# Attention numerator on 64x64 tiles and taps of two depthwise convolutions moved

## The diff under test

- Attention: the query product writes tiles of 64 columns, so that bank j holds channel half j, with the two token halves on the two partition halves. ScalarE's first exponential step and VectorE's query step become two operations of 384 columns each. The denominator uses two matrices (one for each channel half), and the numerator becomes eight matmuls on 64x64 tiles. The rotation table is fetched in that layout, by four transfers a block instead of one.
- lepe taps 1 and 2: instead of adding to an SBUF tile ahead of the sum, VectorE adds them in place to PSUM banks 4 and 5 after the convolution.
- cpe2 taps 1 and 2: VectorE makes them in its chain; ScalarE's two products and GpSimd's two additions are gone, and the chain uses one tile a parity.
- The lags and the order of the attention's stages change on every engine, and TensorE's part of it is written out without a loop.

```diff
@@ top
-TERM_TAPS = (1, 2)
-VECTOR_TAPS = (3, 4, 5, 6)
-CHAIN = 1 + len(TERM_TAPS) + len(VECTOR_TAPS)
+VECTOR_TAPS = (1, 2, 3, 4, 5, 6)
+CHAIN = 1 + len(VECTOR_TAPS)
-def pipelined(eng, count, stages):
+def pipelined(eng, count, stages, unrolled=False):
...
-    pairs = (count - 1 - start) // 2
+    pairs = 0 if unrolled else (count - 1 - start) // 2
@@ SyncE
-                    sp.dma_start(R[3][:, 2 * p * BLK:(2 * p + 2) * BLK],
-                                 t["tab_ch"][ds(b, 1), :, :].rearrange("a p n -> (a p) n")).then_inc(f2_tab[p], 16)
+                    table = t["tab_ch"][ds(b, 1), :, :].rearrange("a (j c) (w s n) -> (a c) w s j n", j=2, w=2, s=2)
+                    for w in range(2):
+                        for s in range(2):
+                            sp.dma_start(region_tile(3, 2 * p + w)[CM * s:CM * s + CM, :].rearrange("p (j n) -> p j n", j=2),
+                                         table[:, w, s]).then_inc(f2_tab[p], 16)
@@ GpSimd
-                pipelined(g, NB, [(3, ta), (1, turned)])
-
-                taps = [add_term("cpe2", tap) for tap in TERM_TAPS]
-                pipelined(g, NB, [(0, tap) for tap in taps])
+                pipelined(g, NB, [(2, turned), (3, ta)])
@@ ScalarE
-                    a.activation(halves(region_tile(3, 8 + p)), pair(0), ACT.Relu, scale=-1.0, bias=col("q_nb"))\
-                        .then_inc(f2_min, 1)
+                    for j in range(2):
+                        last = a.activation(region_tile(3, 8 + p)[:, HC * j:HC * (j + 1)], psum[:, j, 0:HC], ACT.Relu,
+                                            scale=-1.0, bias=col("q_nb", j))
+                    last.then_inc(f2_min, 1)
...
-                pipelined(a, NB, [(0, query_exp), (1, reciprocal), (1, lepe_centre)])
+                pipelined(a, NB, [(3, lepe_centre), (0, query_exp), (1, reciprocal)])
...
-                tap, first, second = terms("cpe2", 1, 0, f2_t2, g_t)
-                mlp = [(4, gelu(0)), tap, (6, sign), (4, gelu(1)), first, second, (4, gelu(2)), (3, g_root),
+                mlp = [(4, gelu(0)), (0, first_tap), (6, sign), (4, gelu(1)), (4, gelu(2)), (3, g_root),
@@ TensorE
-                    product(0, [(w_q, image_rows(0, b))]).then_inc(f2_q, 1)
+                    for j in range(2):
+                        for s in range(2):
+                            last = pe.matmul(psum[CM * s:CM * s + CM, j, 0:HC], w_q[:, CM * j:CM * j + CM],
+                                             image_rows(0, b)(s), start=True, stop=True)
+                    last.then_inc(f2_q, 1)
...
-                    product(2, [(kmean, static(tile(p)))]).then_inc(f2_den, 1)
+                    for j in range(2):
+                        last = pe.matmul(psum[:, 2 + j, 0:HC], kmean[j][:, :], static(tile(p))(j), start=True, stop=True)
+                    last.then_inc(f2_den, 1)
...
-                    for s in range(2):
-                        pe.matmul(psum[:, 4 + s, 0:HC], kv[:, :], static(region_tile(3, 4 + p))(s), start=True, stop=False)
-                        last = pe.matmul(psum[:, 4 + s, 0:HC], kv_rot[:, :], static(region_tile(3, 6 + p))(s), start=False,
-                                         stop=False)
+                    pe.sem_inc(shift_begun, 1)
+                    for which, weights in enumerate((kv, kv_rot)):
+                        for j in range(2):
+                            for s in range(2):
+                                half = slice(CM * s, CM * s + CM)
+                                last = pe.matmul(psum[CM * j:CM * j + CM, 4 + s, 0:HC], weights[half, CM * j:CM * j + CM],
+                                                 static(region_tile(3, 4 + 2 * which + p)[half])(j), start=(which == 0),
+                                                 stop=False)
                     last.then_inc(f2_num, 1)
...
-                pipelined(pe, NB, [(0, query), (1, denominator), (2, attend), (3, project), (2, convolve)])
+                pipelined(pe, NB, [(3, attend), (3, convolve), (4, project), (0, query), (1, denominator)], unrolled=True)
@@ VectorE
+                def bank_tap(n):
+
+                    def stage(b, p):
+                        if n == 1:
+                            v.wait_ge(f2_conv, done(i, b))
+                        else:
+                            v.wait_ge(side_taps, sided(i, "lepe", b, 1))
+                        v.scalar_tensor_tensor(out=rows_of(pair(4)),
+                                               in0=prow(0, b, *TAPS[n]).rearrange("p (a r) w -> p a r w", a=2),
+                                               scalar=tap_weight("lepe", TAPS[n]), in1=rows_of(pair(4)),
+                                               op0=ALU.mult, op1=ALU.add).then_inc(side_taps, 1)
+                    return stage
...
-                    v.scalar_tensor_tensor(out=halves(tile(p)), in0=pair(0), scalar=col("q_b1"),
-                                           in1=halves(region_tile(3, 8 + p)), op0=ALU.add, op1=ALU.max).then_inc(f2_phi, 1)
+                    for j in range(2):
+                        half = slice(HC * j, HC * (j + 1))
+                        last = v.scalar_tensor_tensor(out=tile(p)[:, half], in0=psum[:, j, 0:HC], scalar=col("q_b1", j),
+                                                      in1=region_tile(3, 8 + p)[:, half], op0=ALU.add, op1=ALU.max)
+                    last.then_inc(f2_phi, 1)
...
-                pipelined(v, NB, [(2, left), (2, right), (0, query_phi), (1, weigh), (3, residual2), (2, add_taps)])
+                pipelined(v, NB, [(1, query_phi), (2, weigh), (3, bank_tap(1)), (3, bank_tap(2)), (3, add_taps),
+                                  (4, residual2)])
...
-                mlp = [(1, taps[0]), (1, taps[1]), (5, x3), (1, taps[2]), (1, taps[3]), (1, tap_7), (1, tap_8),
-                       (3, g_normalise)]
+                taps = [(1, chain_tap(v, i, "cpe2", tap, 1, chain_tile)) for tap in VECTOR_TAPS]
+                mlp = taps[:2] + [(5, x3)] + taps[2:] + [(1, tap_7), (1, tap_8), (3, g_normalise)]
```

More of the change, by code:

```diff
@@ L45 @@
 CHIP_COLS = ["fc1_o", "mag_s", "mag_o", "mag_ns", "mag_no", "ph_s", "ph_o", "ph_ns", "ph_no", "nalpha", "xz_b",
-             "in_o", "act_o", "q_b1", "q_nb", "w3_s", "spare", "zero", "one", "eps", "tiny", "Dsum", "root", "root2"]
+             "in_o", "act_o", "q_bs", "q_b1", "q_nb", "w3_s", "spare", "zero", "one", "eps", "tiny", "Dsum", "root", "root2"]
 def tap_column(tap):
     return 3 * (tap[0] + 1) + tap[1] + 1
-def pipelined(eng, count, stages):
+def pipelined(eng, count, stages, unrolled=False):
     deepest = max(lag for lag, _ in stages)
@@ L238, in build @@
         kbias = mat("kbias")
-        kv, kv_rot, kmean = mat("kv"), mat("kv_rot"), mat("kmean")
+        kv, kv_rot = mat("kv"), mat("kv_rot")
+        kmean = [mat(f"kmean{j}") for j in range(2)]
         fc1 = mat("fc1", 4 * P)
@@ L250, in sided @@
             return i * (6 * NB) + (b * 2 + (convs.index(conv) * 2 * NB + taps))
-        def termed(i, b):
-            return i * NB + (b + 1)
-        groups = {"fc1_b": 4, "taps": 36, "l1taps": 6, "l1_D": 4, "fc1_o": 4}
+        groups = {"fc1_b": 4, "taps": 36, "l1taps": 6, "l1_D": 4, "fc1_o": 4, "q_bs": 4, "q_b1": 2, "q_nb": 2}
         at, width = {}, 0
@@ L278, in chain_tap, with chain_tile @@
             return stage
-        def chain_tile(conv, n, p):
-            return region_tile(0, 2 * n + p)
+        def chain_tile(p):
+            return region_tile(0, p)
         block_signals = []
@@ L395, in build @@
         borders = sem("borders")
-        term_done = {n: sem(f"term_done{n}") for n in TERM_TAPS}
         tap_done = [sem(f"tap_done{n}") for n in range(CHAIN)]
@@ L407, in credit @@
             for n, s in enumerate(tap_done):
-                if owner == ("a" if n == 0 else "g" if n in TERM_TAPS else "v"):
+                if owner == ("a" if n == 0 else "v"):
                     eng.sem_inc(s, CREDIT)
@@ L452, in build @@
         ]
+        for j in range(2):
+            for s in range(2):
+                loads.append((cols[CM * s:CM * s + CM, at["q_bs"] + 2 * j:at["q_bs"] + 2 * j + 2],
+                              t["cols"][CM * j:CM * j + CM, at["q_b"]:at["q_b"] + 2]))
         for conv in shifted:
@@ L716, in middle @@
                 pipelined(g, NB, [(0, gate)])
[L718 to L724, removed]
                 all_done(g, i, d_mm)
@@ L746, in turned @@
                     g.wait_ge(f2_phiz, done(i, b))
-                    g.wait_ge(f2_tab[p], landed(i, b, p))
+                    g.wait_ge(f2_tab[p], i * (32 * NB) + (b * 32 + (64 - 32 * p)))
                     g.wait_ge(f2_num, done(i, b - 2))
@@ L870, in middle, with first_tap @@
                 norm_run = [(0, turned), (2, root), (1, squares)]
[L872 to L899, removed]
+                def first_tap(b, p):
+                    a.wait_ge(g_t, done(i, b - 2))
+                    a.wait_ge(f2_t2, done(i, following(b)))
```

(43 more changed lines are left out.)

## The computation

```python
# tokens n = 96*96, channels c = 128, 8 heads of 16 channels
q = elu(x @ qk_w[:, :c] + qk_b[:c]) + 1
kmean = k.mean(axis=tokens)
z = 1 / (einsum('nhd,hd->nh', q, kmean) + 1e-6)
kv = einsum('nhd,nhe->hde', rope(k), v) / n
out = einsum('nhd,hde->nhe', rope(q), kv) * z
ta = out + dwconv3x3(v, lepe_w, lepe_b)                    # "lepe"
t = shortcut + (ta * act_res) @ outproj_w + outproj_b
t = t + dwconv3x3(t, cpe2_w, cpe2_b)                       # "cpe2"
t = t + gelu(layernorm(t) @ fc1_w + fc1_b) @ fc2_w + fc2_b
```

## The kernel as it stood

| | before |
|---|---|
| median of 3 runs | 3672.01 us |
| profiled execution | 3667.39 us |
| span of the profile | 3665.6 us |
| TensorE matmul busy | 2985.8 us (81%) |
| VectorE busy | 2420.4 us (66%) |
| ScalarE busy | 2283.3 us (62%) |
| GpSimd busy | 970.9 us (26%) |
| chain that ended last, by engine | PE 55%, DVE 20%, issue 10%, ACT 9%, DMA 3% |

### One profiled run, no edit

The page is one execution under the profiler, slowest core; times in us unless marked ns, Lnnn a source line. Parts: engine busy times, 40 slices in busy tenths (PEclk is TensorE's granted clock), DMA queues, the critical chain, the costliest instruction groups (busy, mean ns, idle before and its releaser), DMA issues.

```text
span 3665.6 us, 54188 instructions
## 1 busy us (share of the span) xinstructions
PE 2985.8 (81%) x17884; PEld 1609.4 (44%) x17884; DVE 2420.4 (66%) x2565; ACT 2283.3 (62%) x2585; POOL 970.9 (26%) x564
## 2 busy tenths in 40 slices
PE   3788876969988877778998888686989988769699
PEld 2444335435544434434554443443555444354355
DVE  5677557875559647687465965768736686577771
ACT  2787545467679645447777874643857876454484
POOL 0035003631005401462101530245300152025430
PEclk9999998979999999889999999987999999989799
DMA  2001473500200257440020044652002005555101
GB/s 69 15 1 40 120 206 113 155 9 0 71 25 0 58 138 205 122 112 9 0 95 1 0 116 126 185 145 62 9 18 78 0 0 151 142 168 138 37 0 52
DMA packets 137265, 274.30 MB, mean 75 GB/s; under 512 B 17219, under 2 KB 93702, under 8 KB 137094
## 3 DMA queue, kind: packets, MB, share of 16 engines
q1 hardware_dynamic: 137094, 272.01, 26.8%
HBM read 194.07 MB, written 77.88 MB: 74 GB/s over the span
## 4 chain that ended last, share of the span: by engine, by line
PE 55%; DVE 20%; issue 10%; ACT 9%; DMA 3%; POOL 1%; DVEq 1%; SPq 1%; ACTq 0%; POOLq 0%
PE psum L1052 31%; PE psum L1313 5%; PE psum L1072 5%; DVE work L1491 5%; PE psum L1103 3%; PE psum L1120 3%; DVE region L1592 2%; DVE psum L1482 2%; DVE region L276 2%; DVE work L1476 2%; PE psum L1123 2%; DMA work<-scratch_dwc 2%; PE psum L1271 2%; PE psum L1272 2%; DVE region L1536 1%
## 5 line engine op out<-in xcount | busy, mean ns | idle before, releaser
L1546 DVE SCALAR_TENSOR_TENSOR work<-region,cols,work 128x768 f32<-128x768 f32 x288 | 397.9, 1382 | 16.1 <-DVE work L1546 8.0
L698 POOL TENSOR_TENSOR work<-work,region 128x768 f32<-128x768 f32 x96 | 174.4, 1816 | 503.9 <-DVE work L1476 503.9
L722 POOL TENSOR_TENSOR region<-region 128x768 f32<-128x768 f32 x96 | 204.8, 2136 | 375.5 <-ACT region L897 369.7
L1052 PE MATMUL psum<-region,m_cen 128*128 128x384 f32 (+1 forms) x384 | 162.8, 550 | 172.2 <-DVE region L1660 64.0
L1052 PE MATMUL psum<-region,m_fc 128*128 128x384 f32 (+1 forms) x768 | 283.2, 492 | 10.5 <-ACT work L1004 10.5
L1313 PE MATMUL psum<-work,m_fc 128*128 128x384 f32 x768 | 282.7, 492 | 0.0
L1052 PE MATMUL psum<-work,m_avg 128*128 128x384 f32 x576 | 226.9, 519 | 15.1 <-ACT work L859 7.2
L276 DVE SCALAR_TENSOR_TENSOR region<-region,cols 128x768 f32<-128x768 f32 x192 | 223.8, 1166 | 22.3 <-POOL region L722 10.6
L1004 ACT ACTIVATE work<-psum,cols 128x768 f32<-128x768 f32 x192 | 172.9, 900 | 89.5 <-PE psum L1052 87.4
L1052 PEld LDWEIGHTS psum<-region,m_fc 128*128 128x128 f32 x768 | 144.4, 192 | 121.1 <-ACT work L1004 36.6
L1313 PEld LDWEIGHTS psum<-work,m_fc 128*128 128x128 f32 x768 | 142.1, 190 | 112.5 <-DVE region L1664 22.2
(11 more groups left out here) (233 smaller groups left out, 7360.5 us busy)
## 6 DMA issues: line engine op xcount, KB each, us to landing
work<-scratch_cpe SPq DMA_DIRECT2D x192, 196.0 KB, 4.0
work<-scratch_dwc SPq DMA_DIRECT2D x192, 196.0 KB, 4.1
work<-scratch_lepe SPq DMA_DIRECT2D x192, 196.0 KB, 3.8
region<-in_tab_ch SPq DMA_DIRECT2D x48, 768.0 KB, 5.5
region<-in_x SPq DMA_DIRECT2D x48, 384.0 KB, 3.3
region<-in_tab_tok SPq DMA_DIRECT2D x48, 384.0 KB, 3.3
out<-work SPq DMA_DIRECT2D x48, 384.0 KB, 2.3
scratch_cpe<-region SPq DMA_DIRECT2D x44, 392.0 KB, 4.3
```

Of the source, the lines that this page charges most:

```text
L698: g.tensor_tensor(tile(2 + p), tile(p), flat(2, sweep_block(sweep, b)), ALU.mult).then_inc(c["du"], 1)
L722: g.tensor_tensor(chain_tile(conv, n, p), chain_tile(conv, n - 1, p), chain_tile(conv, n, p), ALU.add).then_inc(tap_done[n], 1)
L1052: last = pe.matmul(psum[:, bank + s, 0:HC], weights[:, :], moving(s), start=(n == 0), stop=(n == len(terms) - 1))
L1546: v.scalar_tensor_tensor(out=by_row(tile(acc + p)), in0=prow(k, b, *TAPS[n]), scalar=tap_weight(conv, TAPS[n]), in1=by_row(tile(acc + p)), ...
```

## Forecast, written ahead of the run

TensorE was taken to bound the attention and later MLP blocks. Gains of 14 (attention), 5.5 (MLP start) and 1 us (later MLP blocks), 20.5 an image, times four give 82 us: 3672 becomes 3590, range 3540 to 3640.

## Timing with the edit

New time over old: 0.984, so faster.

The changed kernel took 3612.33 us (median of 4 runs, 3608.61 to 3617.99) beside 3669.35 us for the kernel before (4 runs). The ratio is 0.984, 95% interval 0.9817 to 0.9863: 57 us or 1.6% faster, where 82 us had been forecast. The forecast of 3590 us is 22 us too low; its range of 3540 to 3640 holds the time.

A forecast was written before the change was run, and what follows sets the result against it.

The forecast's parts named there:

- TensorE paces the attention, period 8.75 us: Attention stage: TensorE sets the pace, convolutions of successive blocks 8.75 us apart, its products leaving hardly a gap.
- The numerator falls by 1.3 us: Attention, TensorE: eight products on four 64x64 tiles, four at a time, take 1.35 us instead of 2.67.
- The period falls to 7.45 us: Attention: the block period falls from 8.75 to about 7.45 us, the new loop of about 6.7 us staying hidden.
- 12 periods gain in full, less 2 us for the extra lag: Attention: 12 blocks times 1.3 us, less about 2 us for the extra stage of lag, give 14 us an image.
- The taps in PSUM keep VectorE out of the way: Attention, VectorE: side taps moved into the bank behind the convolution take about 1.05 us each, instead of up to 2.33.
- The MLP's start gains 5.5 us an image: MLP stage: without GpSimd's additions, three blocks of taps need 24.7 us and start about 3 us earlier, 5.5 us an image.
- Its later blocks gain 1 us: MLP stage, later blocks: paced by TensorE, they gain perhaps 1 us an image.
- The feared way to a slower kernel: Attention: half-width query tiles not side by side, bank's loop past 9 us; about 3680 us; slower 0.07, the same 0.06.

## Afterwards

### Why the prediction was right in its direction and too high in its gain

**What made the kernel 57 us faster.** TensorE paces the attention stage with five products a block, and one of them, the numerator, now runs on four 64x64 tiles; besides, the taps at the start of the MLP stage begin earlier and run undisturbed. With the cpe2 taps alone moved, the kernel took 3650.0 us, 20 less than before. With everything changed except that the numerator stays at full width (one run; it leaves out the separation of the token halves, at the same size of the other work) it took 3678.6, and the tiles brought that to 3612.3. So the steps are -20 (cpe2), +29 (the attention's new layout, lags and taps without its tiles) and -66 (the tiles).

**TensorE paces the attention, period 8.75 us: right.** Five products fill the step in both traces, and in each variant the period followed TensorE's products: 7.62 us with the query back at full width, 7.77 with the projection moved beside the denominator, 7.97 in the changed kernel and 9.10 with the numerator at full width.

**The numerator falls by 1.3 us: right for its matmuls, not for the chain.** It was expected to fall from 2.67 us to 1.35. The 2.67 was read from a block that lasted 8.83 us; in a block of 8.75 us the numerator took 2.58. On the chain it fell to 1.45, by 1.13 us, because it now has a change of tile shape of its own.

**The period falls to 7.45 us: the step that failed.** It fell to 7.97. The prediction took the other products over at their old price and left out what it costs to change the shape of the tiles. A product on the same tile shape as the one ahead takes 1.29 us; behind another shape, 1.45 (query and numerator) to 1.49 (projection and denominator). The change put five such transitions into a block instead of two: three more at 0.16 to 0.20 us each are the missing 0.5 us. With the projection moved beside the denominator (four transitions) the period was 7.77 us, with the query back on 128x128 tiles instead (three transitions; it leaves out the division into channel halves, at the same amounts of work) 7.62, while the number of groups and waits stayed the same. The kernel before had shown it: query and denominator there take 2.78 us behind the convolution, not 2.58.

One sum fits five traces. Matmuls of one shape start 0.32 us apart, also where two, four or eight of them start together on part tiles (1.29 us for a product of four such steps; the convolution has six, a full-width numerator eight). The kernel before has 26 steps and two changes in its 8.75 us, the changed kernel 22 and five in 7.97, and the variants 22 and four in 7.77, 22 and three in 7.62, 26 and four in 9.10. What is left for each change is 0.17 to 0.18 us in every one of them. With 22 steps and still two changes the period would have been about 7.45 us (an estimate from these numbers), which is the forecast. The part tiles themselves are not slower: the extra time stands at the change, where the starts are 0.41 to 0.46 us apart, and in the step behind it, with 0.35 to 0.43.

The Trainium skill's page "TensorEngine Tiling (Array Packing)", section "Key Properties", says: "Changing tiling mode (not just tile) drains the TensorE". The trace agrees that a change costs time: 0.16 to 0.20 us for each, nothing between neighbours of one shape.

**12 periods gain in full, less 2 us for the extra lag: off, in the kernel's favour.** At the measured period this sum gives 12 times 0.78 less 2, or 7.4 us an image; the attention gained 11.7, near the forecast 14. That is in part luck, two errors against each other. The stretch ahead of the first product with the gate, GpSimd's last operation of a block, did not grow (29.9 to 29.2 us). And three of the eleven steps, the first and the last two, in which some products are absent, fell from 25.5 us together to 21.2, or 7.05 each. They are paced by the loop of numerator, convolution, two taps in PSUM and sum. It had been put at 6.7 us and took 7.05; in the other eight steps it was hidden, as expected.

**The taps in PSUM keep VectorE out of the way: harmless, and hardly needed.** They fell from 2.19 us to 1.02, but with the taps put back in SBUF the kernel took 3611.1 us, the same. VectorE had room for one slow tap, and only one of the two was slow.

**The MLP's start gains 5.5 us an image: right.** From the last of these products with the gate to the first normalisation, 34.9 us fell to 29.7; three blocks of taps took 24.9 us instead of 27.3, and started 2.9 us sooner after that product. **Its later blocks gain 1 us: wrong.** Twelve normalisations span 154 us before and after, though GpSimd's additions and two of ScalarE's products are gone.

**The feared way to a slower kernel did not come.** The half-width query tiles ran side by side (1.45 us for the product, the change of shape included), and the loop through the PSUM banks stayed at 7.05 us, far from 9.

**The rest.** Of the 23 us between the forecast gain of 82 and the 59 by which the span fell, the attention is 9, the MLP's start and its later blocks 6, and parts that these stretches don't cover 8. Of these 8 us, 2.6 are the start: four small loads of the query's bias stand ahead of the others (5 issues in 3.07 us), and VectorE's first wait ends at 24.54 us instead of 21.91. The other 5 or so is not explained; repeated times of one kernel lie 6 to 21 us apart.

### What to carry to other kernels

When products of several tile shapes alternate on a busy TensorE, count the changes of shape as well as the columns: here each cost 0.16 to 0.20 us, a seventh of a 1.29 us product. Put products of one shape next to each other (here the period fell from 7.97 to 7.77 us by that, though the time did not show it), and before laying out a small product on part tiles ask whether its neighbours then lose more. A slow operation on a neighbouring engine is worth removing only as far as it overruns the step of the engine that paces.

### What the runs showed of the hardware

- A change of TensorE's tile shape cost 0.16 to 0.20 us here, between tiles of 64x64, 64x32, 128x64 and 128x128 in the orders that were run; between neighbours of one shape there was no such gap, even with a semaphore wait between them (denominator and projection, 2.78 us together behind another shape).
- Four 64x64 matmuls run side by side: the numerator's eight took 1.45 us with the change of shape, where its four of full width took 2.58.
- VectorE and GpSimd slowed each other where both read two operands from SBUF: a tap takes 1.02 us alone and 2.33 in step with GpSimd, whose operation goes from 1.82 to 2.53. With one of the tap's operands in PSUM they stayed at 1.02 and 1.82. Of two taps in a row, the one that started ahead of GpSimd's operation kept its 1.02 us. The Trainium skill's page "SBUF — State Buffer", section "Who interferes with whom", says that a DVE instruction with two SBUF inputs contends with a GpSimd instruction that reads SBUF; the trace agrees, by these numbers.
